# Feed-forward weights by casting DMAs from GpSimd, overflow test by ORs, in a gated cross-attention block

**Trace summary.** One profiled execution on the slowest core, in us unless ns is written; L12 is line 12 of the kernel. 1 busy time (PEld: TensorE's weight loads), 2 busy tenths in 40 slices (PEclk: granted clock), 3 DMA queues, 4 the chain that ended last, 5 costly groups with the idle time before them and its releaser, 6 DMA issues.

```text
span 127.1 us, 2061 instructions; the slowest of 8 cores (113.8 to 127.1 us)
## 1 busy us (share of the span) xinstructions
PE 89.5 (70%) x760; PEld 66.6 (52%) x760; DVE 80.8 (64%) x166; ACT 57.8 (45%) x101; POOL 36.0 (28%) x49
## 2 busy tenths in 40 slices
PE   4745799089395019999994299988973955798860
PEld 4623797079192019476662267666850743575520
DVE  0624735055478003579989108659989999999962
ACT  4035459404101005259793065497625345596360
POOL 5353044000000002122426012312176773632600
PEclk9998559955968655799999555999997699999999
DMA  2999999999999994393885994058996997000014
GB/s 86 213 159 291 220 129 126 144 130 132 139 131 151 175 145 81 109 274 95 186 310 110 325 382 184 0 188 235 278 237 148 377 391 298 2 3 5 0 35 140
DMA packets 12574, 21.49 MB, mean 169 GB/s; under 512 B 1490, under 2 KB 5778, under 8 KB 12562
## 3 DMA queue, kind: packets, MB, share of 16 engines
q1 hardware_dynamic: 12562, 21.34, 72.3%
HBM read 15.99 MB, written 0.52 MB: 130 GB/s over the span
## 4 chain that ended last, share of the span: by engine, by line
DVE 31%; DMA 28%; PE 21%; SPq 7%; issue 5%; ACT 2%; POOL 2%; POOLq 2%; DVEq 0%
DMA k_stacks<-ones 16%; DVE wq_raw L1063 9%; PE scoresT L460 7%; DMA wq_raw<-in_wqT 6%; SPq L293 6%; PE work L393 5%; DMA q_stack<-neg_lo 5%; PE sums L473 5%; DVE wq_raw L1058 3%; DVE probs L1045 3%; PE work L437 2%; DVE normed L954 2%; DVE work L979 2%; DVE w_up L1040 2%; POOLq L105 2%
## 5 line engine op out<-in xcount | busy, mean ns | idle before, releaser
L979 DVE CUSTOM_DVE_ANT_0 work<-work,mask 128x256 f32<-128x256 f32 (+1 forms) x32 | 17.4, 575 | 9.6 <-PE work L437 9.4
L759 ACT ACTIVATE probs<-scoresT 128x1024 f32<-128x1024 f32 (+3 forms) x16 | 11.1, 702 | 23.8 <-PE scoresT L460 23.8
L460 PE MATMUL scoresT<-q_stack,k_stacks 98*128 98x256 f32 x64 | 13.7, 351 | 11.3 <-issue 7.1
L1251 POOL TENSOR_SCALAR_AFFINE_SELECT probs<-probs 128x256 f32<-128x256 f32 x16 | 6.7, 417 | 52.2 <-ACT probs L759 52.2
L460 PEld LDWEIGHTS scoresT<-q_stack,k_stacks 98*128 98x128 f32 x64 | 11.1, 239 | 13.8 <-issue 8.7
L529 PEld LDWEIGHTS scoresT<-h2T,w_up 128*128 128x128 fp8e4 x208 | 14.8, 101 | 5.5 <-issue 1.9
L529 PE MATMUL scoresT<-h2T,w_up 128*128 128x128 fp8e4 (+1 forms) x208 | 16.8, 238 | 1.2 <-DVE wq_raw L1058 0.6
L437 PE MATMUL work<-k_stacks,q_stack 96*128 96x256 f32 (+1 forms) x32 | 13.1, 468 | 6.3 <-DMA q_stack<-q_lo 5.8
L1063 DVE TENSOR_SCALAR wq_raw<-wq_raw 128x256 uint16<-128x256 uint16 (+1 forms) x13 | 14.1, 1082 | 0.5
L539 PE MATMUL work<-w_down,wq_raw 128*128 128x512 fp8e4 x32 | 9.4, 393 | 6.3 <-DVE wq_raw L1063 6.1
L437 PEld LDWEIGHTS work<-k_stacks,q_stack 96*128 96x128 f32 x32 | 7.4, 260 | 9.8 <-issue 8.2
(11 more groups left out here) (100 smaller groups left out, 173.8 us busy)
## 6 DMA issues: line engine op xcount, KB each, us to landing
w_ring<-in_w_gating SPq DMA_DIRECT2D x16, 512.0 KB, 6.4
w_ring<-in_w_linear SPq DMA_DIRECT2D x8, 512.0 KB, 5.8
k_stacks<-k_hi SPq DMA_DIRECT2D x8, 256.0 KB, 9.6
wq_raw<-in_wqT SPq DMA_DIRECT2D x4, 256.0 KB, 8.7
k_stacks<-k_lo SPq DMA_DIRECT2D x4, 256.0 KB, 12.0
q_stack<-q_hi SPq DMA_DIRECT2D x8, 128.0 KB, 7.8
wq_raw<-in_woT SPq DMA_DIRECT2D x1, 1024.0 KB, 6.5
x_res<-in_x SPq DMA_DIRECT2D x2, 256.0 KB, 3.2
```

The source lines that it names most:

```text
L460: last = nc.tensor.matmul(scoresT[kt % 2][:, h // 2, T * (h % 2):T * (h % 2) + T], k_stack[g][0:STACK, h, P * kt:P * kt + P], q_stack[g][0 ...
L759: nc.scalar.activation(probs[kt][:, :, HALF * kt:T], scores[:, :, HALF * kt:T], ACT.Exp, scale=SCALE).then_inc(exp_ready, 1)
L979: last = nc.vector.tensor_tensor_reduce(scores, scores, mask[:, KT * P - places:KT * P], 1.0, MASKED, ALU.add, ALU.max, row_max[g % 2][:, ...
```

**Timings so far.**

- time, median of 3 runs: 126.84 us (125.39 to 126.87)
- span of the profiled execution (slowest core, core 3): 127.1 us
- spans of the other cores: 113.8 to 122.2 us
- busy: TensorE, VectorE, ScalarE, GpSimd: 89.5, 80.8, 57.8, 36.0 us
- mean granted TensorE clock of core 3: 0.839
- DMA: bytes and mean rate: 21.49 MB, 169 GB/s
- largest shares of the chain that ended last: VectorE 31%, DMA 28%, TensorE 21%

**Computes.**

```python
x = x + tanh(g_xattn) * xattn(layernorm(x), ctx_512, Wq, Wkv_expand, Wout)   # causal softmax attention, fp32
x = x + tanh(g_ffn)   * ffn(layernorm(x), w_gating, w_linear)

def ffn(x, w_gating, w_linear):            # FEATURES 512, HIDDEN 2048; all products of fp8 e4m3 operands
    gate_value = gelu(qdot(x, w_gating[0]))
    ff1 = qdot(x, w_gating[1])
    return qdot(gate_value * ff1, w_linear)
```

**Modification.** The ring, the chunks and all conversions go. GpSimd issues 12 casting DMAs of 1 MB (fp32 read, fp8 written straight into `w_up` and `w_down`): two after its last piece of the query weights, the others one by one behind the triangles of the groups' score units. TensorE and VectorE wait for each portion's own semaphore. GpSimd's products and the squares are replaced: VectorE ORs the weights' bits, 1024 16-bit words per partition at a time, behind the last steps' activations, masks the highest exponent bits and takes the maximum. TensorE's warm-up is 16 matmuls of 32 rows each in place of 9 of 128 rows.

```diff
-            load_chunk(0)
             stack_keys(0)
             stack_queries(0)
...
-            for c in range(6, NC):
-                load_chunk(c)
+    SLICES, KPART, JPART = F // CHUNK, KD // 2, 4
+    PORTIONS = []
+    for m in range(SLICES):
+        PORTIONS += [("gating", i, k, m) for i in range(2) for k in range(0, KD, KPART)]
+        PORTIONS += [("linear", j, 0, m) for j in range(FT // SLICES * m, FT // SLICES * (m + 1), JPART)]
+    PIECES = [("gating", k, i) for k in range(KD) for i in range(2)] + [("linear", j, 0) for j in range(0, FT, JPART)]
...
+            def load_portions(first, end):
+                for n in range(first, end):
+                    kind, a, k, m = PORTIONS[n]
+                    if kind == "gating":
+                        f = slice(CHUNK * m, CHUNK * m + CHUNK)
+                        dst = w_up[:, k:k + KPART, a, f]
+                        src = w_gating[a, P * k:P * (k + KPART), f].rearrange("(k p) f -> p k f", p=P)
+                    else:
+                        dst = w_down[:, a:a + JPART, :]
+                        src = w_linear[P * a:P * (a + JPART), :].rearrange("(j p) d -> p j d", p=P)
+                    pool.dma_start(dst, src).then_inc(portion_in[n], 16)
...
             wq_low(POOL_WQ[1])
+            load_portions(0, 2)
             for g in range(GROUPS):
                 for kt in range(KT):
...
+                    if g < 2 or kt < 2:
+                        n = 2 + KT * g + kt
+                        load_portions(n, min(n + 1, len(PORTIONS)))
...
-            for i, (a, b) in enumerate(PRODUCTS):
-                nc.gpsimd.tensor_tensor(products[i], chunk_home(a), chunk_home(b), ALU.mult
-                                        ).then_inc(products_ready, 1)
...
+            def join_bits(first, end):                                      # VectorE
+                for n in range(max(first, 1), end):
+                    before = piece_bits(0) if n == 1 else seen_bits
+                    if n >= 2:
+                        dve.wait_ge(bits_joined, n - 1)
+                    nc.vector.tensor_tensor(seen_bits, before, piece_bits(n), ALU.bitwise_or).then_inc(bits_joined, 1)
...
-            convert(11)
-            activations(1)
-            convert(13)
-            activations(2)
...
-            pair_sums(2)
...
+            for n in range(1, 8):
+                activations(n)
             activations(8)
+            join_bits(0, 4)
             activations(9)
+            join_bits(4, 7)
             activations(10)
+            join_bits(7, 10)
             activations(11)
             activations(12)
+            join_bits(10, len(PIECES))
+            dve.wait_ge(bits_joined, len(PIECES) - 1)
+            nc.vector.tensor_scalar(seen_bits, seen_bits, HIGHEST_BITS, None, ALU.bitwise_and).then_inc(bits_ready, 1)
+            dve.wait_ge(bits_ready, 1)
+            nc.vector.tensor_reduce(most_bits[:, :], seen_bits, axis=AX.X, op=ALU.max).then_inc(bits_ready, 1)
```

More of the change, by code:

```diff
@@ L47 @@
 TO_THREE_BITS = 2.0**20
-FINITE = 3.0e38
 def flamingo_core(nc, x, ctxT, key_weight, g_xattn, g_ffn, wqT, wkvT, woT, w_gating, w_linear, out):
@@ L65, in flamingo_core @@
     CHUNK = 1024
[L66 to L84, removed]
+    SLICES, KPART, JPART = F // CHUNK, KD // 2, 4
[4 more added lines that the diff above has]
+    PIECES = [("gating", k, i) for k in range(KD) for i in range(2)] + [("linear", j, 0) for j in range(0, FT, JPART)]
+    HIGHEST_BITS = 0x4040
     DVE_WQ, POOL_WQ = (1, 2), (0, 3)
-    WARM_UP = 9
+    WARM_UP = [P] * 3 + [HALF]
     RING = 6
@@ L157, in flamingo_core @@
         table_loader = sb("table_loader", [P, 1], F32)
-        squares = ctx_raw[:, :].bitcast(FP8).rearrange("p (i c) -> p i c", c=CHUNK)
-        square_sums = sb("square_sums", [P, NS], F32)
-        square_total = sb("square_total", [P, 1], F32)
+        seen_bits = ctx_raw[:, :].bitcast(U16)
+        most_bits = sb("most_bits", [P, 1], F32)
         all_finite = sb("all_finite", [P, 1], I32)
@@ L166, in flamingo_core @@
         slab_bf = [raw.bitcast(BF16)[:, 1::2].rearrange("p (k f) -> p k f", f=SLAB) for raw in slab_raw]
-        products = [probs[i // 2][:, i % 2 * 2:i % 2 * 2 + 2, :].rearrange("p h t -> p (h t)").bitcast(BF16)
-                    for i in range(len(PRODUCTS))]
         binades = probs[0][:, :, :].rearrange("p h t -> p (h t)").bitcast(BF16)
@@ L190, in flamingo_core @@
         wq_in = [sem(f"wq_in{g}") for g in range(GROUPS)]
-        chunk_in = [sem(f"chunk_in{i}") for i in range(RING)]
-        conv_dve, conv_act = sem("conv_dve"), sem("conv_act")
+        portion_in = [sem(f"portion_in{i}") for i in range(len(PORTIONS))]
         ctx_hi_ready, ctx_lo_ready = sem("ctx_hi_ready"), sem("ctx_lo_ready")
@@ L217, in flamingo_core @@
         y_ps, y_ready, out_ready, out_stored = sem("y_ps"), sem("y_ready"), sem("out_ready"), sem("out_stored")
-        products_ready, pair_sums_ready = sem("products_ready"), sem("pair_sums_ready")
-        squares_ready, squares_ps, total_ready, finite_known = (
-            sem(n) for n in ("squares_ready", "squares_ps", "total_ready", "finite_known"))
+        bits_joined, bits_ready, bits_ps, finite_known = (
+            sem(n) for n in ("bits_joined", "bits_ready", "bits_ps", "finite_known"))
         slab_in = [sem(f"slab_in{i}") for i in range(SLAB_PARTS)]
@@ L229, in flamingo_core, with wait_portion @@
         block = stack.enter_context(nc.Block())
[L231 to L250, removed]
+        def wait_portion(queue, *portion):
+            queue.wait_ge(portion_in[PORTIONS.index(portion)], 16)
         def step_places(n):
@@ L281, in _ @@
         def _(sp):
[L282 to L289, removed]
             def to_stack(dst, part, src, done):
@@ L338, in _ @@
             sp.wait_ge(const_step, 4)
-            sp.dma_start(k_stacks[PARTS:STACK, :, :, :].bitcast(F32), ones[:, :]).then_inc(ones_ready, 16)
+            sp.dma_start(k_stacks[PARTS:STACK, :, :, :].bitcast(F32), ones[:, 0:P]).then_inc(ones_ready, 16)
             stack_queries(2, (False, ))
@@ L342, in _ @@
             stack_queries(2, (True, ))
-            load_chunk(1)
             stack_keys(3)
@@ L346, in _ @@
             stack_queries(3)
-            load_chunk(2)
-            load_chunk(3)
             stack_rows(2)
@@ L354, in _ @@
             sp.dma_start(wo_raw[:, :, :], woT.rearrange("(k p) o -> p k o", p=P)).then_inc(wo_in, 16)
-            load_chunk(4)
             for i, g_in in enumerate((g_xattn, g_ffn)):
@@ L358, in _ @@
                              ).then_inc(small_in, 16)
-            load_chunk(5)
             stack_rows(3)
-            for c in range(6, NC):
-                load_chunk(c)
             for i, (tt, c0, c1) in enumerate(OUT_PARTS):
@@ L545, in _ @@
             pe.wait_ge(const_step, 4)
-            for _ in range(WARM_UP):
-                nc.tensor.matmul(work[0][:, 0:P], ones[:, :], ones[:, :], start=True, stop=True)
+            for n in WARM_UP:
+                for h in range(HEADS):
+                    rows = slice(HD * h, HD * h + HD)
+                    nc.tensor.matmul(banks[h][:, 0:n], ones[rows, 0:P], ones[rows, 0:n], start=True, stop=True)
             pe.wait_ge(consts_ready, 1)
@@ L659, in _, with wait_gating @@
                 project_out(1, [g])
[L661 to L665, removed]
+            def wait_gating(m):
+                for i in range(2):
+                    for k in range(0, KD, KPART):
+                        wait_portion(pe, "gating", i, k, m)
             def turn(tt):
@@ L676, in _ @@
             pe.wait_ge(exp_ready, KT * GROUPS)
-            wait_chunks(0, NG // SLICES)
+            wait_gating(0)
             pe.wait_ge(h2T_ready, 1)
@@ L684, in _ @@
                 if n == 2 * SPLIT:
-                    wait_chunks(IN_SLICE, IN_SLICE + NG // SLICES)
+                    wait_gating(1)
                 up(n)
@@ L695, in _ @@
                     jp, tt, tiles = STEPS[n - 2]
-                    wait_converted(pe, IN_SLICE * (jp // NL_SLICE) + NG // SLICES + jp % NL_SLICE)
+                    wait_portion(pe, "linear", 2 * jp // JPART * JPART, 0, 2 * jp * SLICES // FT)
                     down(n - 2, range(tt, tt + tiles))
-            wait_converted(pe, NC - 1)
+            wait_portion(pe, "linear", FT - JPART, 0, SLICES - 1)
             for tt in range(TT):
@@ L702, in _ @@
                 down(len(STEPS) - TT + tt, [tt])
[L704 to L707, removed]
+            pe.wait_ge(bits_ready, 2)
+            nc.tensor.matmul(sums[0][:, 0:1], ones[:, 0:P], most_bits[:, :], start=True, stop=True
+                             ).then_inc(bits_ps, 1)
             def general_path():
@@ L767, in wo_part @@
                 copy(wo_hi[:, g, :], wo_raw[:, g, :], wo_hi_ready)
[L769 to L782, removed]
             def wq_part(g):
@@ L787, in wq_part @@
                 copy(wq_hi[:, :, f], wq_raw[:, :, f], wq_hi_ready)
-            def convert(c):
```

(69 more changed lines are left out.)

**Estimate beforehand.** VectorE was taken to limit the feed-forward part, TensorE after the change, and transfer waits the first half. Terms -6 -2 +1 +4 -2 gave -5 us, thus 121.8 us; range 116 to 127.5 us.

**After the run.** New time over old: 1.145, so slower.

The kernel after took 144.93 us (median of 4 runs, 144.2 to 148.53) against 126.5 us before: a ratio of 1.145, with a 95% interval of 1.133 to 1.158. It is slower, where a gain of 5 us was forecast. Some executions of any of these kernels run in a slower state, some per cent longer, like the 148.53 us here; medians and ranges hold them, this ratio and its interval do not. The profiled execution has a span of 142.5 us on its slowest core, core 7.

The account below looks back on a forecast made before the run.

Parts of the forecast that it names:

- the gain given to the second half of attention: Later rows of maxima: no longer queued behind weights, they may give back 2 us of their 6.66 us landing.
- +4 us for two portions in the middle of the first stacking: Start, before first scores: weights on another queue from about 21 us make the first scores begin some 4 us later.
- 6 us for TensorE's idle time: Feed-forward part: with VectorE relieved, TensorE becomes the limit, saving about 6 us over 20 us of small steps.
- 2 us for conversions and a stretched normalization: Ahead of the feed-forward small steps: removing conversions and the stretching of the normalization saves 2 us.
- 1 us back for the ORs: Near the end: eleven ORs, a mask and a maximum on VectorE are charged 1 us.
- the two prices considered: Added VectorE operations near the end: at 0.68 us each, 9 us, fit beside TensorE; at 1.22 us, 16 us, do not.
- stretched roundings: Feed-forward VectorE: some eight roundings, slowed while GpSimd multiplies weight chunks, give back about 1.6 us each.
- The strongest way to lose: Casting transfers hold the stacking back by 8 us or more and ORs cost 1.22 us each: near 130 us; slower, 0.17.
- 5.6 us for two portions: Start: two portions, 2 MB, at 286 GB/s over a 0.76 share take about 5.6 us of all engines.

**Why the prediction was wrong.**

**Main cause.** The 12 MB of feed-forward weights moved to a second DMA queue, and ten of their twelve 1 MB portions were issued during attention, beside the small stacking transfers that attention's path waits for. In the three waits that followed, GpSimd's queue took 91.5%, 100.8% and 78.8% of the DMA engines, SyncE's 11.9%, 1.7% and 16.1%. Three landings held the path 12.49, 8.00 and 11.11 us where the kernel before waited 6.66 us once. First scores to first `up` grew from 42.6 to 63.4 us. With those ten portions issued only after the last rows of maxima had landed, this stage took 38.4 us; with four of them left in place, the one wait beside them stayed at 12.22 us and the other two left the chain. Plain copies at the same places gave 149.88 us, so the loss does not need the cast.

**The step that failed** is the gain given to the second half of attention: the later rows of maxima would "no longer queue behind weights, which may give 2 us of the 6.66 back". It took a second queue for a way past the weights, and the ten portions issued there were charged nothing. In place of 2 us gained, the stage lost 20.8 us; two of the landings that held it were such rows, 4 KB each, at 8.00 and 11.11 us. Two queues share the same 16 engines, and this one had up to four megabyte transfers in flight. The old order was a protection: in one queue the last rows, issued by 66.7 us, stood ahead of eighteen of the 24 chunks. Some of the new delay reached the rows through their own queue: the 1 MB of output weights ahead of the last rows landed in 17.7 us, where it took 6.5 us before.

The Trainium skill ("DMA: Bandwidth & Descriptors", Queues, rings and completion order) says that each engine takes turns between its queues, a whole packet of descriptors at a time. The trace agrees that a second queue gets no private engines; the shares, 581 packets to 46 in 8 us, are far from equal turns, and no run here shows what sets them. Whether smaller portions, or another engine's queue, would have done less harm was not run.

**The start was over-charged.** The forecast was +4 us for two portions in the middle of the first stacking; the first scores came 1.0 us later, and the row of ones landed in 20.78 us instead of 20.16 us. Here SyncE's queue had a deep backlog and kept 80.4% of the engines between 25 and 45 us, GpSimd's got 28.7%. That the first portions did little harm tells nothing of the later ones.

**The feed-forward part came out right, in part by luck.** Forecast: 6 us for TensorE's idle time, 2 us for conversions and a stretched normalization about its start, 1 us back for the ORs, 7 us in all. Measured: 34.8 to 28.1 us, 6.7 us. The mechanism holds: the rounding that took 1.86 us beside GpSimd's products takes 0.23 us, an OR of 1024 words takes 0.68 us, the cheaper of the two prices considered (0.68 and 1.22 us), and the chain runs mostly through TensorE until 124.2 us. The terms differ. (The trace has seven stretched roundings and seven conversions, where some eight and six were counted; their sum stays near 20 us.) TensorE's idle time in this stage fell by 4.2 us, from 9.8 to 5.6 us; the other 2.5 us are its same 246 matmuls, 24.98 us before and 22.49 us after, at a granted clock of 0.95 and 1.00, which the forecast had not counted. And the ORs cost more than 1 us: three of them, 2.1 us, stand behind each of the activations of steps 8, 9 and 10, and the chain is VectorE's from 124.9 us on. TensorE waited 2.0 us there for a rounding, and the last output values began some 1.4 us after ScalarE had their input ready.

The Trainium skill ("SBUF — State Buffer", SBUF: two separate sides) has VectorE and GpSimd share a pair of ports under an exclusive lock; the trace agrees, the 1.86 us being seen only while a 2.00 us product ran.

**The clock took its part, as a consequence.** TensorE's granted clock was 0.57 between 60 and 70 us and 0.50, the lower of its two levels (1.2 of 2.4 GHz), between 90 and 100 us, when it waited for rows, against 0.99 at 60 to 70 us before. A score unit of four matmuls took 1.15 us behind such waits and 0.67 us at the full clock. Of the 20.8 us, 15.1 us are more idle time of TensorE (5.35 us before, 20.43 us after), and 5.7 us are the same 400 matmuls running slower (37.22 us at a mean clock of 0.82, 42.93 us at 0.71). With ten portions late, and the same new warm-up, they took 34.89 us at 0.90: the slower matmuls went with the waits, so the warm-up did not cause them.

**The strongest way to lose** had been named (the transfers hold the stacking back), but at 8 us, in the first stacking, and with ORs at 1.22 us each. The range ended at 127.5 us because the second half of attention was given a gain.

**What to carry to other kernels.**

Bulk loads moved to a queue of their own lose their place in the order: whatever small transfer the path waits for can share the engines with all that is in flight, so ask at each such transfer how many megabytes are beside it. When loads leave an ordered queue, price what their place in it did, not only the instructions that go with them. And check that the bulk still fits between the last critical transfer and its first use: here late weights cost 7.7 us and early ones 20 us, and none of the placements tried was shown to be faster than the ring.

**What the runs showed of the hardware.**

The portions did not move slower over the whole span than the old chunks did. They took 45.5 us of all engines for 12.58 MB read, 277 GB/s; if the other transfers needed the same 47.0 us in both kernels, the chunks took 44.9 us, 280 GB/s. As plain copies on GpSimd's queue the same weights took 32.2% of 148.2 us, 47.7 us. In single stretches the pace differs more. With ten portions late and nothing beside them, 80 to 100 us shows

```profile
q0 software_dynamic: 2081, 1.51, 108.3%
```

1.51 MB written, four times that read: 302 GB/s at a share of 1.08, about 279 GB/s for full engines. The old chunks made 1.95 MB between 86 and 94 us at 91.8%, about 265 GB/s, and 2.34 MB between 100 and 106 us at 102.7%, about 380 GB/s. No run shows what sets the difference. The forecast had its 5.6 us for two portions from 100 to 110 us, a fast stretch; at 277 GB/s they are 7.6 us, and even so its +4 us was too much.
